# Two W1 blocks requested during the modulation, and the last two W1 pairs of the last tile placed behind its third W2 group

**Trace summary.** How to read it: one execution, slowest core, us unless ns; L and a number is a source line. 1 busy time by engine, 2 the same in 40 slices (tenths; PEclk the granted TensorE clock), 3 DMA queues, 4 the chain that set the end, 5 groups by cost and what they waited for, 6 DMA issues and landing times.

```text
span 1351.1 us, 21620 instructions; the slowest of 8 cores (1343.1 to 1351.1 us)
## 1 busy us (share of the span) xinstructions
PE 1291.3 (96%) x7692; PEld 745.9 (55%) x7789; DVE 762.7 (56%) x1749; ACT 313.4 (23%) x465; POOL 50.8 (4%) x98
## 2 busy tenths in 40 slices
PE   7997878899999999999999999999999999999997
PEld 1222534565656566666656565656666666656573
DVE  2526277655565657575656555665757475656401
ACT  1211252412213121313121222213121312121220
POOL 1011001000000000000000000000000000000000
PEclk9988899999999999999999999999999999999998
DMA  8999999547575664747475748566574746472642
GB/s 288 302 232 199 204 208 199 175 120 211 133 205 146 161 184 126 183 142 193 109 229 141 204 133 234 133 182 170 143 172 140 185 132 198 104 215 95 211 142 100
DMA packets 129243, 235.87 MB, mean 175 GB/s; under 512 B 80387, under 2 KB 80695, under 8 KB 124658
## 3 DMA queue, kind: packets, MB, share of 16 engines
q1 hardware_dynamic: 114992, 180.73, 46.6%
q0 software_dynamic: 13248, 53.16, 17.8%
q10 hardware_dynamic: 898, 0.59, 0.3%
HBM read 211.05 MB, written 25.24 MB: 175 GB/s over the span
## 4 chain that ended last, share of the span: by engine, by line
PE 85%; DMA 9%; DVE 2%; issue 1%; ACT 1%; DVEq 1%; SPq 0%; POOL 0%; ACTq 0%; POOLq 0%
PE ps L663 30%; PE ps L683 29%; PE ps L545 6%; DMA w2r<-W2T 5%; PE ps L640 4%; PE ps L713 4%; PE ps L637 3%; DMA w2bf_scr<-w2r 3%; PE ps L608 2%; PE ps L605 2%; DMA w2r<-w2bf_scr 1%; PE ps L580 1%; PE ps L609 1%; PE ps L606 1%; PE ps L696 1%
## 5 line engine op out<-in xcount | busy, mean ns | idle before, releaser
L683 PE MATMUL ps<-w2r,hid 128*128 128x512 bf16 x1996 | 446.9, 381 | 17.8 <-DMA w2r<-W2T 16.3
L663 PE MATMUL ps<-h2t,w1t 128*128 128x256 bf16 x4096 | 462.0, 273 | 1.4 <-ACT h2t L1172 1.3
L663 PEld LDWEIGHTS ps<-h2t,w1t 128*128 128x128 bf16 x4096 | 396.8, 98 | 61.7 <-issue 9.0
L683 PEld LDWEIGHTS ps<-w2r,hid 128*128 128x128 bf16 x2016 | 195.8, 98 | 256.0 <-issue 30.5
L1289 ACT ACTIVATE hid<-ps 128x512 bf16<-128x512 f32 x256 | 152.7, 597 | 402.4 <-PE ps L663 402.1
L842 DVE TENSOR_TENSOR tmp<-ps,qsb 128x512 f32<-128x512 f32 x32 | 22.1, 692 | 167.3 <-ACT qsb L1265 167.3
L816 DVE TENSOR_SCALAR h1t<-h1t,sacol 128x256 bf16<-128x256 bf16 x128 | 34.3, 342 | 132.3 <-DMA h1t<-xnb 114.4
L789 DVE BATCH_NORM_STATS2 st<-xs 128x6 f32<-128x512 f32 x128 | 79.1, 681 | 12.5 <-DMA xs<-x 7.9
L1271 ACT ACTIVATE hls<-ps 128x512 f32<-128x512 f32 x32 | 19.1, 597 | 203.7 <-PE ps L640 199.9
L640 PE MATMUL ps<-ut,h2t 128*128 128x512 bf16 x255 | 60.4, 379 | 0.1
L637 PE MATMUL ps<-wgc,h2t 128*128 128x512 bf16 x226 | 56.4, 379 | 3.6 <-ACT h2t L1172 2.0
(11 more groups left out here) (212 smaller groups left out, 904.9 us busy)
## 6 DMA issues: line engine op xcount, KB each, us to landing
w2r<-w2bf_scr SPq DMA_DIRECT2D x240, 512.0 KB, 5.5
xs<-x POOLq DMA_DIRECT2D x32, 512.0 KB, 7.5
out<-xs POOLq DMA_DIRECT2D x30, 512.0 KB, 3.0
w2r<-wmod SPq DMA_DIRECT2D x12, 1024.0 KB, 8.8
xs<-wmod SPq DMA_DIRECT2D x12, 1024.0 KB, 9.8
w1t<-W1T POOLq DMA_DIRECT2D x8, 1024.0 KB, 45.8
w2r<-W2T POOLq DMA_DIRECT2D x16, 512.0 KB, 17.2
w2bf_scr<-w2r SPq DMA_DIRECT2D x16, 512.0 KB, 9.0
```

What stands on the lines that cost most here:

```text
L663: mm = pe.matmul(psap[:, 2 + p % 2, T * j:T * (j + 1)], w1t[:, grp, c, o:o + 128], h2t[:, t % 2, c, :], start=(c == 0), stop=(c == 7))
L683: mm = pe.matmul(bout[g][h], hid[:, w % 2, 2 * i + j, 128 * g:128 * (g + 1)], w2r[:, k % 4, j, 512 * h:512 * (h + 1)], start=(w == 0 and i ...
```

**Old kernel.**

| what | value |
|---|---|
| time, median of 3 | 1351.32 us |
| profiled execution: its time; its span (slowest core) | 1352.19 us; 1351.1 us |
| spans of the 8 cores | 1343.1 to 1351.1 us |
| granted clock, cores | 0.980 to 0.985 |
| PE busy | 1291.3 us, 96% |
| chain that ended last | PE 85%, DMA 9%, DVE 2% |
| DMA share by 40 slices, first eight (0 to 270 us) | 8 9 9 9 9 9 9 5 |
| issue to landing, modulation weights | 8.8 and 9.8 us (medians of the two staging buffers) |
| issue to landing, W1 blocks | 45.8 us (median of 8) |

**Task.**

```python
mod = (silu(c) @ wmod).reshape(16, 6, 1, 1024)      # c: 16x1024, wmod: 1024x6144
sa, ca, ga, sb, cb, gb = mod[:, 0..5]               # ga, gb: sign * max(|.|, 0.25)
h = layernorm(x) * (1 + ca) + sa                    # x: 16 x 2048 x 1024
x1 = ifft(fft(h) * filt(D)).real                    # D: scalar from the first rows of h
bits = (sigmoid(x1 @ W_el + b_el) > 0.5)            # 24 bits a token, then a Golay correction
x = x + ga * (x1 + corrected @ W_le + b_le)
h = layernorm(x) * (1 + cb) + sb
r = clip(layernorm(h) @ router_W.T + router_b, -10, 10)
phi, idx = top_k(softplus(r), 8)                    # of 512
Z = phi / (sum(phi) + 1e-6) * tanh(sum(phi))
dyn = ((h . U[idx]) * Z) @ V[idx] * gamma           # U, V: unit rows
static = gelu(h @ W1.T) @ W2.T                      # W1: 4096x1024, W2: 1024x4096
x = x + gb * (static + dyn)
```

**Patch.** The gpsimd queue asks for W1 blocks 0 and 1 once the modulation's products 8 and 12 are done; the other six are asked for, as before, after the Hankel copies (`ccst`, `nnst`) have landed. In the last tile, W1 pairs 14 and 15 come after W2 group 2 instead of before it. Other tiles keep their order.

```diff
@@ gpsimd_program
         pool.dma_start(out=lnbc[:], in_=lnbh[:]).then_inc(S["lnb_d"], 16)
+        for q in range(2):
+            pool.wait_ge(S["wm_used"], 8 + 4 * q)
+            w1_load(pool, q)
         pool.wait_ge(S["ccst_d"], 16)
         pool.wait_ge(S["nnst_d"], 16)
-        for q in range(8):
+        for q in range(2, 8):
             w1_load(pool, q)
@@ tensor_program
             pe_w2(pe, t, 1)
-            for p in range(12, 16):
+            for p in range(12, 16 if nxt else 14):
                 pe_w1(pe, t, p)
             if nxt:
                 pe_route(pe, n, 0)
             pe_w2(pe, t, 2)
+            if not nxt:
+                pe_w1(pe, t, 14)
+                pe_w1(pe, t, 15)
```

**Estimate beforehand.** The prediction took TensorE to be bound by the last W2 reload at the tail and by DMA waits at the front; 3.6 + 2.4 + 3.5 = 9.5 us off 1351.3 gave 1341.8 us, range 1334 to 1348.5.

**Effect.** The kernel needs nearly the same time, 0.42% less.

The changed kernel takes 1345.5 us (median of 5, 1344.89 to 1347.74) where the one before takes 1351.43 us in the same comparison: 5.9 us less, ratio 0.9958 with a 95% interval of 0.9943 to 0.9972. The profiled execution took 1346.49 us; its slowest core spans 1345.5 us, the eight span 1337.0 to 1345.5 us.

A forecast was written before the change was run, and what follows sets the result against it.

The forecast's parts named there:

- The last W2 reload starts sooner: Last tile: two W1 pairs moved behind the third W2 group start the last reload about 3.6 us sooner, leaving 2.1 us wait.
- The clock: Joined stage after the last tile's wait: a shorter gap keeps the granted clock up, at least 1.7 us, counted as 2.4.
- The earlier W1 blocks: Front: two W1 blocks asked for 20 to 35 us earlier shorten the queue ahead of the W2 casts, saving 3.5 us.
- the front's 3.5 us: Front: estimated saving out of 16.3 us of TensorE waits for W2 casts, the rest mostly paid by slower modulation loads.
- The strongest rival: Before the first tile: halved modulation loads make TensorE wait some 12 us, kernel ends near 1357 us; chance of slower 0.04.

**Why the prediction was right, and which term was too large.**

The change has two parts: at the tail, two W1 pairs of the last tile behind its third W2 group; at the front, two W1 blocks asked for during the modulation. The main cause of the measured 5.9 us is the reordering in the last tile. Timed without the earlier W1 loads in later comparisons, it took the kernel from 1355.96 to 1350.43 us (ratio 0.9961, 5.3 us) and once more from 1356.19 to 1350.03 us (0.9959, 5.5 us); and in the traces of the change itself the stretch from the first tile's last products to the end falls from 1093.2 to 1087.6 us, 5.6 us on the median core, where the prediction had 6.0 for this part.

- **The last W2 reload starts sooner.** The prediction put 3.6 us on moving two W1 pairs behind the third W2 group, because the slots of the ring are asked for again only as that group uses them. From the start of the second group to the first matmul of the fourth, which is joined with the routed part, the slowest core took 26.45 us before (1307.55 to 1334.00) and takes 22.98 us after (1308.25 to 1331.23): 3.5 us, and 3.2 us in the mean of the cores. Right, and the 2.01 us of wait that are left are near the 2.1 that were forecast. What the forecast did not see is that 1.37 us of them stay where the reload has landed: the stage also waits for the GELU of the last pair, and on a core with that wait it starts 0.67 us after this GELU. So more pairs behind the group would have gained 0.6 us at most on the slowest core, as an estimate from these two waits.
- **The clock.** The prediction counted 2.4 us for a joined stage that no longer starts cold. On that core the stage took 13.47 us before and takes 10.52 after; over the cores it took 12.2 to 13.5 us before (12.7 in the mean) and 10.5 after. In all the traces with the tail as before and nothing in the gap, 24 cores, TensorE waited 4.2 to 5.7 us and the first eight matmuls then took 3.0 to 3.6 us; on the 32 cores with the pairs moved it waited 1.4 to 2.4 us and they took 1.89 us (1.67 where the trace holds seven of them). With 24 useless matmuls put into the wait and no other edit, the kernel took 1354.48 us against 1355.96 (ratio 0.9982, or 2.4 us, with 0.7 to 4.1 by its interval), and the stage began at its full rate on all cores. Right, and shown, with 2.2 us in the mean of the cores.
- **The earlier W1 blocks.** The prediction gave them 3.5 us, since the transfer engines were busy already and most of the gain would be paid for by slower modulation loads. The payment is there: in the changed kernel the first W1 pair starts at 139.1 us in the mean of the cores against 132.9, and TensorE's waits for modulation weights rise by 4.4 us. The gain is there too: waits for W2 casts fall from 13.2 to 5.2 us, in part because TensorE comes later. What a shorter queue is worth unpaid was measured by leaving the two blocks out altogether: ratio 0.9937, 8.5 us. Fetched early instead, the blocks alone gave 0.9977, 3.1 us, so between five and six of the 8.5 us are paid, as the later start of the first pair (140.4 against about 135 us in those comparisons) says as well. The prediction counted the blocks as asked for 20 to 35 us earlier; the two were, by 35 and 15 us, but the other six were asked for 13 us later (87.5 against 74.4 us), because the copies that the queue waits for first came late too. So the fourth W2 piece landed only 4.1 us earlier (157.4 against 161.5 us).
- **The term that was too large.** 1341.8 us was forecast, 1345.5 measured, inside the range of 1334 to 1348.5. The term is the front's 3.5 us: in the comparison of the result the first tile's last products start only 1.2 us earlier in the mean and 1.1 us on the latest core (256.57 against 257.64). The queue ahead of the W2 casts did get shorter by about as much as was forecast, the 4.1 us above; most of it did not reach the end of the first tile, and the wait on VectorE told below is where part of it is seen to go. In the later comparison the whole change brought 8.3 us. That difference of some 2.5 us between the two results is inside what their intervals allow (0.9943 to 0.9972 against 0.9923 to 0.9955). Whether the front is worth less in the first comparison than in the later ones, where the kernel before is some 4.5 us slower, stays open: each trace is one execution, and where a core's first tile ends scatters by about 7 us.
- **The strongest rival** was a modulation delayed by 12 us and not given back, with the kernel near 1357 us. The delay was half as long (6.2 us in the mean) and was given back by the end of the first W2 group (the work behind it starts at 164.4 us in the mean against 164.2).
- **Given back only so far.** Part of what the W2 waits no longer cost turns into a wait on VectorE later in the first tile, ahead of the second routing product: 0.3 us in the mean of the cores before, 2.9 us in the changed kernel (2.89 on its slowest core, 5.19 at most) and 2.3 us with the blocks left out. In the changed kernel this wait costs the clock as well: on four of the five cores that waited 2.9 us or more the granted clock of that product was 0.58 to 0.60 and its eight matmuls took about 3.1 us (the fifth lacks one in its trace), where they took 1.89 us on the three that waited about 1 us or less. That VectorE sets the limit there is read from these waits and was not tried by itself.

The Trainium skill ("DMA: Bandwidth & Descriptors", Queues, rings and completion order) says that each transfer engine goes round robin between the queues that have work. Here, after 30 us and on the slowest cores, the 1 MB modulation loads land 14.3 and 13.4 us after issue (medians of the two staging buffers) with the gpsimd queue's blocks beside them, where they took 9.6 and 7.2 before. This fits; no run here tells round robin from another way of sharing.

**What to carry to other kernels.**

When a ring's last reload is waited for at the end, move work that doesn't need it behind the group that frees its slots: the reload starts sooner, and the work fills the gap that would also cost the clock (3.2 and 2.2 us here, in the mean of the cores). Look at what else the stage waits for, since the moved work can become the last to be ready (a GELU here). A prefetch that is moved into a stage whose transfers are already busy is worth only what is left after that stage has paid; leave the transfer out altogether once to see the upper bound (8.5 us here, of which 3.1 were kept), and see what the same queue asks for next, since it can be held up in turn (13 us here). When cores differ by some microseconds, look for the point after which all of them take the same time: ahead of it and behind it the parts of a change can be read apart.

**What the runs showed of the hardware that was not expected.**

- Two waits of TensorE in the same place, 5.70 and 2.01 us, differ in what follows: 0.50 of the clock for some 6 us after the longer, 1.00 throughout after the shorter. Work whose result nobody reads was worth 2.4 us (0.7 to 4.1) for that reason alone. The loss can come after less: in the first tile of the changed kernel a wait of 2.89 us was followed by a granted clock of 0.60 over the next 3.1 us.
- The same program's first tile ends anywhere from 250.5 to 257.6 us on the eight cores of one execution, and from there to the end the cores differ by less than 3 us (1092.6 to 1095.4). The scatter arises ahead of that point, where the transfer engines are busy at shares of 0.7 to 1.0 until about 240 us; that this is its cause was not tried.
- The kernel before took 1351.4 us in one comparison and 1356 us in later ones (1352.4 at most, and 1353.6 at least); another chip is the likely reason and is not shown.
